# Cross-attention and gated lookup: the order of the second f16 part and the rounding addition on VectorE

### What does this kernel compute?

```python
x = x + xattn(layernorm(x), ctx, mask)   # x, ctx: (4, 512, 512); xattn rounds both to fp8 (one scale each),
                                         # multiplies per batch, and adds the mask
scores = einsum('bsh,vh->bsv', layernorm(x), gate_w) + gate_b      # 1251 columns
max_idx = argmax(scores, axis=-1)
safe_idx = minimum(max_idx, 1249)
x = x + where(max_idx == 1250, layernorm(x), vector_pool[safe_idx, 16])
```

### What was edited?

From step 1 on, `shifts(u)` comes behind `rest_rows(n + 3, ...)`; step 0 keeps its order, and steps without a unit have no `shifts`.

```diff
                 if u < len(UNITS):
                     magics(u)
+                if n == 0:
                     shifts(u)
-                if n == 0:
                     rest(2, 0)
                 if ahead(n, 3):
                     rest_rows(n + 3, 1 - par)
+                if n and u < len(UNITS):
+                    shifts(u)
```

### What does the profiler show before the change?

The page is one execution under the profiler, slowest core; times in us unless marked ns, Lnnn a source line. Parts: engine busy times, 40 slices in busy tenths (PEclk is TensorE's granted clock), DMA queues, the critical chain, the costliest instruction groups (busy, mean ns, idle before and its releaser), DMA issues.

```text
span 191.2 us, 2269 instructions
## 1 busy us (share of the span) xinstructions
PE 136.2 (71%) x741; PEld 74.8 (39%) x741; DVE 146.3 (77%) x236; ACT 90.4 (47%) x124; POOL 119.6 (63%) x137
## 2 busy tenths in 40 slices
PE   0000042775687895999799899995999999999900
PEld 0000031653434343354454445543455455455500
DVE  1779899999784984699699699699876786783541
ACT  2079862999558315853655457258034214210000
POOL 3487770716987365459959969987987246244440
PEclk9999999999999699699999999999999999999995
DMA  6999999399931104203742748239536561563133
GB/s 215 330 391 387 387 386 346 85 146 197 206 69 24 31 0 110 47 11 82 191 111 68 164 101 202 74 98 135 154 82 156 147 168 44 121 165 111 37 135 106
DMA packets 32522, 28.78 MB, mean 150 GB/s; under 512 B 22171, under 2 KB 22427, under 8 KB 32510
## 3 DMA queue, kind: packets, MB, share of 16 engines
q1 hardware_dynamic: 29646, 21.30, 38.4%
q0 software_dynamic: 2864, 7.34, 17.3%
HBM read 19.19 MB, written 4.19 MB: 122 GB/s over the span
## 4 chain that ended last, share of the span: by engine, by line
PE 28%; DVE 21%; POOL 16%; ACT 12%; DMA 10%; issue 9%; SPq 2%; POOLq 0%; DVEq 0%; ACTq 0%
PE scores L992 8%; PE scores L993 8%; PE scores L994 8%; POOL qx L400 5%; DMA x_sb<-in_x 5%; DVE idx L940 4%; DVE sums L934 4%; PE prod L972 3%; DVE cmax L777 2%; DMA z2T<-gate_sb 2%; ACT qw L598 2%; POOL small L455 2%; POOL z L506 2%; ACT qw L591 2%; DVE mv_stats L739 2%
## 5 line engine op out<-in xcount | busy, mean ns | idle before, releaser
L992 PE MATMUL scores<-whi,z2T 128*128 128x512 f16 (+1 forms) x192 | 66.6, 347 | 4.8 <-DMA z2T<-gate_sb 3.6
L993 PE MATMUL scores<-wlo,z2T 128*128 128x512 f16 (+1 forms) x192 | 66.4, 346 | 0.0
L994 PE MATMUL scores<-whi,z2T 128*128 128x512 f16 (+1 forms) x192 | 66.1, 344 | 0.0
L568 ACT ACTIVATE trans<-x_sb,small 128x512 f32<-128x512 f32 x13 | 10.2, 782 | 48.5 <-POOL small L455 46.5
L506 POOL DMA_INDIRECT z<-in_L_ffn_vector_pool,pool_row x16 | 20.0, 1247 | 17.9 <-DVE pool_row L942 16.4
L992 PEld LDWEIGHTS scores<-whi,z2T 128*128 128x128 f16 x192 | 18.9, 98 | 24.4 <-DMA z2T<-gate_sb 5.4
L1002 PE MATMUL scores<-ident,gate_sb 128*128 128x128 f32 (+1 forms) x40 | 7.4, 347 | 28.3 <-DMA gate_sb<-in_L_ffn_gate_w 26.5
L934 DVE CUSTOM_DVE_ANT_0 sums<-scores,gb 128x1251 f32<-128x1251 f32 x15 | 21.8, 1454 | 5.3 <-PE scores L994 5.3
L993 PEld LDWEIGHTS scores<-wlo,z2T 128*128 128x128 f16 x192 | 19.0, 99 | 16.6 <-issue 1.1
L994 PEld LDWEIGHTS scores<-whi,z2T 128*128 128x128 f16 x192 | 18.9, 98 | 16.1 <-issue 1.4
L940 DVE FIND_INDEX8 idx<-top,sums 128x8 uint32<-128x1251 f32 x16 | 23.3, 1455 | 0.0
(11 more groups left out here) (100 smaller groups left out, 213.6 us busy)
## 6 DMA issues: line engine op xcount, KB each, us to landing
ctx_sb<-in_ctx SPq DMA_DIRECT2D x4, 1024.0 KB, 14.9
out<-x_sb SPq DMA_DIRECT2D x15, 256.0 KB, 2.3
x_sb<-in_mask_Bx1xS_ff POOLq DMA_DIRECT2D x3, 1024.0 KB, 14.6
x_sb<-in_x SPq DMA_DIRECT2D x4, 512.0 KB, 5.1
x_sb<-in_x SPq DMA_DIRECT2D x2, 1024.0 KB, 10.2
gate_sb<-in_L_ffn_gate_w SPq DMA_DIRECT2D x2, 1024.0 KB, 14.5
gb<-in_L_ffn_gate_b SPq DMA_DIRECT2D x1, 625.5 KB, 11.9
mask_sb<-in_mask_Bx1xS_ff SPq DMA_DIRECT2D x1, 256.0 KB, 11.5
```

The costliest lines, as they stand in the source:

```text
L992: pe.matmul(dst, z2lo[:, par, k, :], whi[:, k, lo:hi], start=k == 0, stop=False)
L993: pe.matmul(dst, z2hi[:, par, k, :], wlo[:, k, lo:hi], start=False, stop=False)
L994: last = pe.matmul(dst, z2hi[:, par, k, :], whi[:, k, lo:hi], start=False, stop=k == KT - 1)
```

### What were the times without the change?

| | |
|---|---|
| time, median of 3 runs | 193.42 us (191.45 to 193.84) |
| profiled execution | 193.04 us, span 191.2 us |
| granted clock of TensorE | 0.969 |
| TensorE / VectorE / GpSimd / ScalarE busy | 136.2 / 146.3 / 119.6 / 90.4 us |
| VectorE idle ahead of the second part, from 98 us on, for ScalarE's first part (L573) | 9.9 us, 7 times, longest 1.7 |
| GpSimd quantise of x (L400), mean of one | 2025 ns |
| GpSimd addition of gathered rows (L513), mean of one | 1272 ns |

### What was predicted before the run?

The prediction took mutual waits of VectorE, GpSimd and ScalarE to set the pace: 1.2 us more per pair of steps, four pairs 4.8 us, less about 0.8 us of slack, gives 4 us slower; 197.2 us, between 193.6 and 201.0.

### Did it help?

The edit cost 3.8% of the run time.

| | before | after |
|---|---|---|
| time, median of 4 runs | 193.63 us (191.45 to 194.50) | 200.73 us (199.19 to 202.24) |
| ratio | | 1.0379, 95% interval 1.0245 to 1.0514 |
| profiled execution, span | 193.04 us, 191.2 us | 201.03 us, 199.1 us |
| granted clock of TensorE | 0.969 | 0.961 |
| VectorE idle ahead of the second part (L755), for ScalarE's first part | 13.1 us | 18.7 us |

The kernel became slower by 7.1 us. Some runs fall into a slower state (202.24 us after the change, and two of ten in the last experiment, its profiled one among them), and every ratio compares fast runs alone. Of the 7.9 us between the two profiled spans, 1.1 lie ahead of the steps: row 0 of the scores starts at 78.01 us, not 76.89. The change touches nothing there, and the five other kernels of this study start that row between 77.15 and 78.25.

What follows compares the result with a forecast made beforehand.

Steps and rivals of the forecast that it cites:

- the ring: VectorE, GpSimd and ScalarE wait for each other and set the pace: steps come in pairs of 15.3 us.
- the short steps: Steps whose last coefficient takes 0.27 us; the addition would end at about 132.8 instead of 131.23, quantising waiting half a microsecond.
- the long ones: Steps whose last coefficient takes 1.26 us under the addition; second part some 0.7 us earlier, quantising waiting 1.5 us.
- the way to TensorE: TensorE waits 1.95 us for a transposed row, queued behind transfers of quantised x rows, which wait for the delayed addition.
- the stall given back: GpSimd's last coefficient in the long step loses its stall under VectorE's addition; about 1 us, half lost to other waits.
- a pair of steps: One short and one long step, 15.3 us together; estimated to take 1.2 us more with the change.
- the last term: Four pairs cost 4.8 us, less about 0.8 us of slack ahead of TensorE's last rows: 4 us slower.
- four pairs: The pairs of steps that have both operations, VectorE's addition and the second part: 4.8 us more in all.
- The stated extremes: The two outer cases for the kernel's time: 201 us if the stall stays, 191.5 us if freed stalls pay.
- The other side: GpSimd's freed stalls, coefficients and short-step gather, pay for the whole wait; rows reach TensorE earlier, regaining 1.95 us: 191.5 us.

Runs made afterwards that it cites:

- the last experiment: GpSimd's addition of the gathered row put between the coefficients and the gather, in the kernel after the change: 194.62 us, ratio 1.0035.

### Why was the prediction right in its direction and mechanism, and short in its size?

The main cause: with the second f16 part ahead, VectorE adds the pair of values, the addition that rounds, only after ScalarE's first part, which needs GpSimd's coefficients, while GpSimd's quantising (the subtraction that ends the rounding) needs that addition and the coefficients stand behind the quantising. The step became a ring of 8.4 us, where two steps took 15.3 together. That alone costs 4.3 us: so much slower did the change make the kernel when the transfer of the split row (both f16 parts of a tile) went ahead of the quantised x rows in SyncE's queue. In the order of the queue that the kernel has, the later x rows hold the split row back. TensorE stands still 4.19 us ahead of row 9, the scores of tile 9, and then runs on at half its clock. The time rose from 193.63 to 200.73 us, ratio 1.0379 (1.0245 to 1.0514).

- **Right: the ring and what loses in it.** The prediction said that VectorE would idle where the addition had filled the wait, and that GpSimd's quantising would wait for the addition. After the change VectorE idles 1.6 to 1.7 us and GpSimd 2.0 to 2.1 in each of steps 1 to 8 but the first (0.8 and 1.2). With the change kept and GpSimd's addition of gathered rows moved under ScalarE's work, the step fell from 8.4 to 7.64 us and the kernel to 194.62 us. The addition had filled the wait in the short steps alone, though: in the long ones VectorE idled 1.67 us before the change already.
- **Right: the way to TensorE.** It named the transfer of the split row behind the x rows. After the change the split row of tile 9 was issued 7.2 us after it was made, where it had been 3.8. With the change kept and the split row sent first, the ring kept its pace to 0.01 us over seven steps, and the kernel took 194.06 us in place of 200.73. The same queue order without the change took 189.73, so 4.3 us of the change remain with no queue in the way.
- **Right in part: the stall given back.** It said that the last of GpSimd's coefficients would lose its stall of 1 us. It went from 1.26 to 0.50 us in the long step; the rest is a meeting with VectorE's forming of the pair. In the short step, whose coefficient had run 0.27 us alone, it rose to the same 0.50. Behind it, the issue of the gather in the short step fell from 1.75 to 1.09 us, and that brought nothing, since GpSimd then waited for the addition. The Trainium skill, GPSIMD Engine Reference, Key points, says that GpSimd "shares its SBUF interfaces with VectorE", with contention against VectorE instructions that have two SBUF inputs or run in a two-port mode. By that rule the stall follows the addition of the pair, and the trace agrees: the coefficient that ran 0.27 us alone took 1.26 under it.
- **Mis-sized: the pair.** The prediction gave GpSimd half a microsecond of waiting in the short step and 1.5 in the long one, and 1.2 us more for a pair of steps. Both waits measured 2.0 and a pair 16.77 - 15.33 = 1.44 us more. The short step was taken to keep its early coefficients; but the ring closes in every step, so the short step became as long as the other.
- **Failed: the last term, "less about 0.8 us of slack ahead of the last rows on TensorE, gives 4 us".** It looked for the loss at the last unit and took slack off. The loss came at step 6, where there was none to take: before the change, TensorE already waited 1.95 us for row 9. From the start of the scores, quantising in step 6 came 4.68 us later, row 9 started 5.42 later and was done 6.85 later. (The time before, 193.42 us, and the 4 us come to 197.4; the forecast of 197.2 is 0.2 lower.)
- **Missing: what queue and clock add.** The sum priced the ring and nothing else. Its 4 us lie near the 4.3 that the ring costs with the split row sent first, and that is partly luck: a pair was taken too cheap, four pairs were counted where seven steps slow down, and slack was taken off. The delay in the queue that the prediction had named, and the clock behind it, add 2.8 us for which no term stood. With a wait of 4.19 us ahead of it, TensorE had a granted clock of 0.50 for 2.6 us, and row 9 took 7.81 us in place of 6.38, which is 1.4 us of this; before, the wait of 1.95 us had left the clock at 1.00. The length of a wait alone does not tell: with the split row sent first, a wait of 2.04 us was followed by 0.50, while the kernel after kept 1.00 behind one of 2.13.
- **The stated extremes.** 201 us was named as the price if the stall stayed. The time came near it by luck: the stall had largely gone, and the figure was met by the queue and the clock. The other side, 191.5 us, supposed that the freed stalls would pay for the wait; GpSimd spent the freed time waiting for the addition.

What stays open: how much of the 2.8 us between 7.1 (split row behind the x rows) and 4.3 (split row first) belongs to the queue and how much to the clock was not separated by a run. The timeline gives 1.4 us for the clock in row 9.

### What carries over to other kernels?

An operation that fills a wait should not be moved behind the wait if another engine needs its result: follow that result round, and if it comes back to the same wait within a step, its whole length and the wait's enter the step. Put a short transfer that the bottleneck engine needs ahead of larger, later ones in an in-order queue; here that alone took the kernel before from 193.72 to 189.73 us and the changed one from 200.73 to 194.06, as fast as the original. When work is moved into another engine's idle time, check which operation of VectorE runs there at that moment: under GpSimd's addition of gathered rows, VectorE's addition of the pair took 2.47 us in place of 1.22.

### What did the runs show of the hardware that was not expected?

VectorE and GpSimd held each other up in both directions. With GpSimd's addition of gathered rows (1.27 us, two inputs in SBUF) moved ahead of the quantising, VectorE's addition of the pair took 2.47 us in place of 1.22, so it lost about the whole of GpSimd's operation. With the addition moved under ScalarE's work, VectorE's forming of the pair took 1.29 in place of 0.42. The other way, GpSimd's last coefficient took 1.26 us in place of 0.27 under VectorE's addition. VectorE's sums, moments and search for the largest value showed no such stretching: about 1.45, 0.69 and 1.46 us beside GpSimd's operations too.

The line of a transfer on SyncE's queue is not its duration: after the change, the split row of tile 9 was issued at 135.76 us with a line of 1.26 us, and TensorE was released at 139.84. The Trainium skill, Perfetto Trace Analysis, Summary: the profiler window per engine type, says that the window of such a DMA instruction leaves out the actual data movement; the trace agrees, with 4.1 us from issue to use.
